# Another order of mixture sums, norms, queries and maxima ahead of the second attention

**Trace summary.** How to read it: one execution, slowest core, us unless ns; L and a number is a source line. 1 busy time by engine, 2 the same in 40 slices (tenths; PEclk the granted TensorE clock), 3 DMA queues, 4 the chain that set the end, 5 groups by cost and what they waited for, 6 DMA issues and landing times.

```text
span 1180.7 us, 19337 instructions
## 1 busy us (share of the span) xinstructions
PE 893.2 (76%) x6361; PEld 559.8 (47%) x6361; DVE 733.7 (62%) x1822; ACT 484.1 (41%) x1061; POOL 282.9 (24%) x248
## 2 busy tenths in 40 slices
PE   4868796775574299999995556788989887854993
PEld 2546464544363278878883432333333332333662
DVE  3484595785857756666663466487677746346665
ACT  3443636251424334434442310456665556523331
POOL 0333625332310133444320110000000001002551
PEclk9989797898786599999997766699999776656997
DMA  9332020011506411111115935144072014051225
GB/s 289 136 125 107 1 72 1 19 36 54 160 19 196 138 64 51 48 53 49 47 43 175 206 45 89 38 65 83 19 114 51 1 55 125 19 166 58 73 78 174
DMA packets 69500, 98.55 MB, mean 83 GB/s; under 512 B 6528, under 2 KB 56960, under 8 KB 66976
## 3 DMA queue, kind: packets, MB, share of 16 engines
q1 hardware_dynamic: 59808, 62.18, 18.6%
q0 software_dynamic: 9600, 35.14, 11.7%
HBM read 70.10 MB, written 27.13 MB: 82 GB/s over the span
## 4 chain that ended last, share of the span: by engine, by line
PE 50%; DVE 29%; DMA 7%; ACT 7%; issue 4%; POOL 2%; SPq 1%; DVEq 0%; ACTq 0%; POOLq 0%
PE pb L945 10%; PE pb L961 7%; DVE MX L1867 6%; PE pb L733 4%; PE pb L1044 4%; PE pb L962 3%; PE pb L1066 3%; PE pb L755 2%; PE pb L808 2%; PE pb L1022 2%; PE pb L996 2%; DMA xr<-rows,gi 2%; PE pb L1096 1%; PE pb L798 1%; DMA QS<-qd 1%
## 5 line engine op out<-in xcount | busy, mean ns | idle before, releaser
L1298 ACT ACTIVATE m<-pb,b1m 128x128 f32<-128x128 f32 x404 | 115.5, 369 | 174.7 <-PE pb L945 174.6
L1355 ACT ACTIVATE EX<-pb 128x512 f32<-128x512 f32 x256 | 137.1, 597 | 117.4 <-PE pb L1066 116.7
L1867 DVE TENSOR_REDUCE MX<-pb 128x2 f32<-128x1024 f32 x128 | 150.9, 1219 | 45.9 <-PE pb L1022 45.4
L961 PE MATMUL pb<-w,mh 128*128 x404 | 150.4, 382 | 14.7 <-DVE ml L1779 14.4
L945 PE MATMUL pb<-xt,w1h 128*128 128x128 f16 x1616 | 158.5, 222 | 3.5 <-issue 3.5
L945 PEld LDWEIGHTS pb<-xt,w1h 128*128 x1616 | 121.6, 99 | 42.4 <-issue 6.7
L945 PE MATMUL pb<-xt,w1l 128*128 128x128 f16 x808 | 113.4, 222 | 0.0
L962 PE MATMUL pb<-w,ml 128*128 x404 | 110.7, 274 | 0.0
L2081 POOL DMA_INDIRECT outs<-ob,di x62 | 61.4, 990 | 180.5 <-DVE ob L1794 180.5
L1022 PE MATMUL pb<-KS,QS 48*128 48x512 f32 x256 | 71.2, 539 | 25.5 <-DVE MX L1867 19.3
L1066 PE MATMUL pb<-QS,KS 49*128 49x512 f32 x256 | 79.6, 526 | 12.5 <-issue 7.2
(11 more groups left out here) (305 smaller groups left out, 1578.0 us busy)
## 6 DMA issues: line engine op xcount, KB each, us to landing
SR<-in_w1m SPq DMA_DIRECT2D x19, 512.0 KB, 4.2
SR<-in_w2m SPq DMA_DIRECT2D x13, 512.0 KB, 6.2
GB<-outs SPq DMA_DIRECT2D x12, 512.0 KB, 6.3
KS<-kd SPq DMA_DIRECT2D x48, 128.0 KB, 6.3
QS<-qd POOLq DMA_DIRECT2D x24, 256.0 KB, 9.7
SRW<-in_w2m SPq DMA_DIRECT2D x11, 512.0 KB, 4.6
kd<-KHL POOLq DMA_DIRECT2D x8, 512.0 KB, 6.5
vd<-VAB POOLq DMA_DIRECT2D x4, 1024.0 KB, 4.7
```

The costliest lines, as they stand in the source:

```text
L961: pe.matmul(k.ap, h, M.w2[hc][:, bass.ds(regs[j] * 4, 2 * D)], start=hc == 0, stop=False)
L1298: ins = act.activation(M.m32[x % 2][:, h4, :], k.ap[:, h4 * TOK:(h4 + 1) * TOK], M.func, bias=M.b1[:, bass.ds(reg + 4 * g + h4, 1)], scale ...
L1355: act.activation(EX[m % len(EX)][:, i, :], k.ap, ACT.Exp, scale=0.25).then_inc(k.out, 1)
L1867: v.tensor_reduce(mx[:, t, 2 * s:2 * s + 2], k.ap.rearrange("p (j n) -> p j n", j=2), AX.X, ALU.max).then_inc(k.out, 1)
```

**Old kernel.**

| | before |
|---|---|
| median of 3 runs | 1183.16 us |
| the profiled execution's own time / its span | 1182.62 us / 1180.7 us |
| mean granted TensorE clock | 0.843 |
| TensorE, VectorE, ScalarE, GpSimd busy | 893.2, 733.7, 484.1, 282.9 us |
| norms of batch 0 (4 tiles), statistics to last shift | 649.39 to 653.9 us |
| third mixture, first multiply-add on VectorE to last sum into X | 671.49 to 682.21 us |
| fourth mixture, the same | 682.13 to 692.76 us |
| first batch's maxima, first reduction | 700.97 us |
| first exponential of the second attention | 741.82 us |
| maxima in the whole program | 128, mean 1219 ns |

**Reference program.**

```python
x = x + _L0_xattn_ref(_layernorm(x), ctx_1024, ctx_1024, ...)
x = x + _L0_ffn_ref(_layernorm(x), ...)      # route @ experts, then @ W_out + b_out
x = x + _L1_xattn_ref(_layernorm(x), ctx_1024, ctx_1024, ...)
x = x + _L1_ffn_ref(_layernorm(x), ...)

def _L1_xattn_ref(q, k, v, Wq, bq, Wk, bk, Wv, bv, Wo, bo):
    qw, kw, vw = split_heads(q @ Wq + bq), split_heads(k @ Wk + bk), split_heads(v @ Wv + bv)
    scores = jnp.einsum('bhqd,bhkd->bhqk', qw, kw) * inv_sqrt_d
    weights = jax.nn.softmax(scores, axis=-1)
    ctx = jnp.einsum('bhqk,bhkd->bhqd', weights, vw)
    return ctx @ Wo + bo
```

**Change tried.** In `order`, the first nine steps of `qprep(0)` come ahead of the other batches' mixtures, and its remaining steps are taken one for one with batch 1's mixture and three steps of batch 2's. The norms of batches 1 to 3, one call for twelve tiles ahead of the maxima before, become a call for batch 1 ahead of the rest of batch 2's mixture, and one for batches 2 and 3 behind the part of `maxima(0)` that stands in front of the attention. That part grows from 40 to 52 steps (two steps for a maximum, 33 for a half), and batch 3's mixture and `qprep(1)` are its side work. The statistics' buffers and the semaphore counts follow.

```diff
-        ln3 = [stats(LZ, "a0", 4), stats(LZ, "a1", 12)]
-        shift = [LZ("shift0", 128, 4), LZ("shift1", 128, 12)]
+        ln3 = [stats(LZ, f"a{i}", n) for i, n in enumerate((4, 4, 8))]
+        shift = [LZ(f"shift{i}", 128, n) for i, n in enumerate((4, 4, 8))]
@@ order
             p["norms"]([0])
-            beside(chain(*mix[1:]), (p["qprep"](0), QR))
-            p["norms"]([1, 2, 3])
+            q0 = p["qprep"](0)
+            rest = chain(mix[1], islice(mix[2], 3))
+            weave(islice(q0, 9))
+            beside(q0, (rest, 1.0))
+            p["norms"]([1])
+            weave(mix[2])
             m0 = p["maxima"](0)
-            beside(islice(m0, 40), (p["qprep"](1), 1.0))
+            beside(islice(m0, 52), (chain(mix[3], p["qprep"](1)), 1.0))
+            p["norms"]([2, 3])
             p["attend_loads"]()
@@ ScalarE, qprep
-                w.wait_ge(sem("ln3"), 2 if b else 1)
+                w.wait_ge(sem("ln3"), min(b, 2) + 1)
                 w.wait_ge(sem("d_qw1"), 16 * b)
-                at = 4 * (b - 1) if b else 0
-                mv, nt, sh = ln3[b > 0][1], ln3[b > 0][3], shift[b > 0]
+                at, i = 4 * (b == 3), min(b, 2)
+                mv, nt, sh = ln3[i][1], ln3[i][3], shift[i]
@@ VectorE, norms
-                of, sh = ln3[bs[0] > 0], shift[bs[0] > 0]
+                of, sh = ln3[bs[0]], shift[bs[0]]
```

**Predicted.** The prediction took one dependency chain after another, not a busy engine, to bound the kernel where the change acts. Its terms, +1 +6.9 -5, summed to about +2 to +3 us: forecast 1185 us, range 1175 to 1193.

**Effect.** Run time went up by 0.64%.

Twelve runs of the changed kernel had a median of 1192.41 us (1185.18 to 1202.07), twelve of the kernel before 1186.49 us (1178.63 to 1193.54). The ratio is 1.0064, 95% interval 1.0036 to 1.0093: slower by 0.64%, about 7.6 us; the two medians are 5.9 us apart. Every ratio here is the one on record, taken over the fast runs, and it is not the quotient of the two medians beside it: the two differ by up to 0.3%.

The account below looks back on a forecast made before the run.

Parts of the forecast that it names:

- no change, a little slower: Whole kernel: about +2 to +3 us, forecast 1185 us; chance of staying within 1% 0.83.
- the fourth mixture gives them back: Ahead of the attention: mixture (10.5 us) runs after 692.5, cancelling the 8.3 us saved; first half of maxima ends 1 us later.
- Norms of eight tiles behind 26 maxima: Before the exponentials: about 6.1 us of norms end at 749.6, against third query normalisation at 742.79; attention 7 us late (+6.9).
- Six reductions fewer in the first attention: First attention, VectorE 18.16 of 20 us busy: six fewer maxima there give back about 5 us.
- the filled hole counting in full: TensorE's 7.23 us wait: queries land earlier, stall before exponentials absorbed, 1175 us; faster by over 1% had chance 0.07.

**Why the prediction of "no change, a little slower" failed at its main step.**

The prediction was 1185 us, range 1175 to 1193, with 0.83 on no change beyond 1%. The measured 1192.41 us lies just inside; set against the same runs of the kernel before, the loss is 7.6 us by the ratio (5.9 us between the medians), not the 2 to 3 us that were summed. **The main cause is that the longer part of maxima in front of the attention costs time instead of returning it.** With that one number changed in the old order (52 steps of the first batch's maxima instead of 40, which is six reductions more) the kernel was 0.48% slower (interval 0.15 to 0.82%, about 5.7 us); with all the rest of the change and 40 steps it was 0.10% slower (-0.21 to 0.41%).

- *The norms of twelve tiles, 8.3 us ahead of the first maximum, are gone, but the fourth mixture gives them back: the start of the attention 1 us later.* The number came out in the first trace, the way to it did not. The first reduction came at 692.95 instead of 700.97 us, and the queries came back at 692.11 us as forecast, with TensorE idle for 10 us in front of them. But the first half of the maxima ended 0.9 us earlier, not 1 us later, and the first score came 1.0 us later because the negated maxima's way through DRAM took 9.66 us between its two issues instead of 7.78 us, a cost that was in no term. It took 9.6 to 9.9 us in all four traces of the new front and 7.6 to 7.8 us in four of the old one; why stays open. The new front also starts its reductions 0.8 us behind the queries' return, whenever that is, where the old one hid a return up to 2.6 us later behind the norms. So the 1 us was partly luck: from the first mixture to the first exponential the new front took 104.3, 106.4, 106.9 and 107.7 us, the old one 103.3 to 103.6 us.
- *Norms of eight tiles behind 26 maxima hold the third query normalisation, ahead of the exponentials, by 7 us.* Right in kind, too large. The normalisation came at 747.52 instead of 742.79 us, 4.7 us later; counted from the first exponential it came 4.7 us behind instead of 1.0 us, so 3.7 us are the norms' doing. The forecast had the ten reductions in front of the norms start at 731.4 us and take 12 us; they started at 729.69 us and took 11.4 us. Its terms add up to 749.5 us, not 749.6, and 731.4 us lies already 0.8 us behind the 730.58 us of the same reduction in the kernel before, so most of the 1 us of the step above was counted twice. With batch 2's norms moved into VectorE's idle stretch ahead of the maxima the delay was gone and the ratio was 1.0022 instead of 1.0086 for the changed kernel beside it. With 40 steps in front these norms fall into the wait for the negated maxima and delay nothing.
- *Six reductions fewer in the first attention give back about 5 us.* This step failed, and it is the main one. It took the average load of VectorE (18.16 of 20 us in one window) for a price per reduction. The remaining reductions are tied to the attention's exponentials at 1.6 steps to one, two steps to a reduction, so until exponential 48 of 64 each still carries as many as before; the saving could only come behind it. There, at full clock, the tail of the changed kernel with one reduction took 12.1 us and that of the kernel before with seven 13.2 us: 1.1 us returned, not 5. With 52 steps alone not even that was left. TensorE was at half clock (0.52 from 807 to 817 us, busy 9.49 of 10), and the tail took 15.7 us; exponentials 28 to 40 took 18.0 us at a clock of 0.50, where the same exponentials with the same ten reductions took 11.9 us at full clock with the changed order and 40 steps. The attention took 79.1 us instead of 74.6 us.
- *The strongest way to the other side, the filled hole counting in full at 1175 us.* It exists, but not in this kernel. With 52 steps in the old order and the rate lowered from 1.6 to 1.3 the kernel took 1174.80 us (six runs) against 1182.29 us (ratio 0.9906, 0.9868 to 0.9944), its attention 65.2 us. The rate lowered to 1.45 without the six maxima in front did not help (1.0017, 0.9979 to 1.0056). The rate was not lowered in the changed kernel itself. Pace and clock both lie in the 14 us between the two rates: exponentials 28 to 40 took 18.0 us at 0.50 with rate 1.6 and 9.8 us at full clock with 1.3, and since they take 11.9 us at full clock with 1.6, about 6 of these 8 us are the clock and about 2 us the pace. Exponentials 16 to 28, at 0.92 and at full clock, took 12.6 and 9.9 us, which is mostly pace.

The clock was in no term of the prediction. What it costs is shown by equal work at different clocks; what makes it fall is not shown. With 52 steps alone TensorE was granted 0.50 from 777 to 797 us although it was busy 18.0 of these 20 us; the 7 us before it had been busy 5.18 us, pausing briefly for reductions. With the lower rate it was busy 6.33 of the same 7 us and kept the full clock to the attention's end. But how busy it was in those 7 us does not order the other traces: the kernel before, busy 6.13 us, had 0.83 in the 10 us behind them, the changed kernel, busy 6.16 us, 0.67, and its second trace, busy 5.59 us, 0.91.

The Trainium skill, "TensorE: Matmul & The Clock Gate", section "What's actually happening", says that half clock is the default and that activity releases it. The changed kernel agrees: behind TensorE's 10 us without work the clock was 0.50, and eight of the fourth mixture's matmuls took 3.65 us; from 702 us on the clock was 1.00, and the next eight took 1.99 us.

```profile
698.47 3.65 PE L1001 MATMUL pb<-Wout,MT 128*128 128x256 f32 x8 [0.69 <-ACT MT L1159]
...
702.49 1.99 PE L1001 MATMUL pb<-Wout,MT 128*128 128x256 f32 x8
```

The Trainium skill, "TensorE: Matmul & The Clock Gate", section "A second HAM failure mode: psum-queue depth-cycling", describes a clock that swings because TensorE idles briefly and often between groups of matmuls. The swings and the short pauses are both in this attention (0.98, 0.50, 0.50, 0.99 and 0.52 in the five stretches from 770 to 817 us with 52 steps alone), but that the pauses made the clock fall was not isolated.

What the parts sum to: six maxima more in front +5.7 us in the old order, the norms' delay 3.7 us in the trace, the front 1 to 4 us in the traces; together 10 to 14 us, against 7.6 and 10.2 us measured in two comparisons. The largest part is the first; how far they add up exactly stays open.

**What to carry to other kernels.**

Work moved out of a stage that interleaves two streams at a fixed ratio shortens only the end of it (here by 1.1 us for six reductions, at full clock) until the ratio is set anew: count how many of the one are done when each of the other starts, not the busy share. Here filling a hole in front paid only together with the new ratio. And a small chain such as these norms belongs where its engine already waits: a few microseconds behind that wait it is on the path.

**What the runs showed of the hardware.**

- The granted clock moves a stage in which VectorE looks like the limit. The same 12 exponentials, with their scores and ten reductions, took 11.9 us at a TensorE clock of 1.00, 12.1 at 0.95, 14.1 at 0.87, 14.7 at 0.77 and 18.0 us at 0.50, in six traces with the same rate of 1.6 steps to one exponential.
- Lowering the rate of reductions from 1.6 to 1.3 steps, with the six maxima in front, shortened the whole attention from 79.1 to 65.2 us in one trace each; part of it is pace and part is clock.
- At half clock TensorE was busy 9.79 of 10 us (787 to 797 us, 52 steps alone) and still ran fewer matmuls (38) than in the kernel with the lower rate, busy 9.09 of 10 us (56).
- The part of the program that no kernel here changes took 359.6 to 369.6 us in eight traces, a scatter of 10 us. A single trace can't carry a verdict of half a per cent; the ratios over twelve runs (six with the rate of 1.3) can.
- A short way through DRAM, 7.6 to 7.8 us from issue to issue in four traces, took 9.6 to 9.9 us in four others in which 1.5 MB of other reads had been issued a little closer ahead of it.
